# Attention and a routed expert layer on one core: row weights moved to GpSimd, loops written out, the order of the final additions changed

## The diff under test

The row weight is finished in attention: GpSimd forms the exponential of the second logit plus 1, raises it to the power of -1, and multiplies the eight exponentials by it and by a constant, and these products (each twice, 8 bytes) are scattered with the row. In the expert stage SyncE fetches for each row the 8 bytes of the block's own expert, and VectorE computes no weights. All loops with a counter on the device, in both stages, are written out. At the end GpSimd first gathers the rows of the lower position without adding, then adds `x1` by DMA, then adds the rows of the higher position.

```diff
         def passes(eng, step):
-            for it in range(PEELED):
+            for it in range(PASSES):
                 for n in range(SLOTS):
                     step(n, it)
-            with eng.Fori(PEELED, PASSES - 1) as it:
-                for n in range(SLOTS):
-                    step(n, it)
...
             def scatter(b, r):
+                pool.wait_ge(s_ex, b + 1)
+                pool.tensor_scalar(ex_sum[:, 0, :], ex[:, :, E + 1:E + 2].rearrange("p q k -> p (q k)"), 1.0, 1.0,
+                                   ALU.add, ALU.mult).then_inc(s_ex_sum, 1)
+                pool.wait_ge(s_ex_sum, b * 2 + 1)
+                pool.tensor_tensor(ex_sum[:, 1, :], ex_sum[:, 0, :], inverse[:, :], ALU.pow).then_inc(s_ex_sum, 1)
+                pool.wait_ge(s_ex_sum, b * 2 + 2)
+                if b >= 2:
+                    pool.wait_ge(s_scatter[r], 16 * TOP * QT * (b // 2))
+                for q in range(QT):
+                    last = pool.tensor_scalar(rows[:, r, q, ROW:FULL].bitcast(fp32).rearrange("p (e k) -> p e k", k=2),
+                                              ex[:, q, 0:E, None].to_broadcast([P, E, 2]),
+                                              ex_sum[:, 1, q:q + 1], Y_INV, ALU.mult, ALU.mult)
+                last.then_inc(s_weights, 1)
+                pool.wait_ge(s_weights, b + 1)
...
                 for q in range(QT):
-                    extra = rows[:, r, q, ROW:FULL].bitcast(fp32)
-                    act.activation(extra[:, 0:E], logits[:, q, :], ACT.Exp, bias=less_max[:, q:q + 1])
-                    last = act.activation(extra[:, E:2 * E], top[:, q, :], ACT.Exp, bias=less_max[:, q:q + 1])
+                    act.activation(ex[:, q, 0:E], logits[:, q, :], ACT.Exp, bias=less_max[:, q:q + 1])
+                    last = act.activation(ex[:, q, E:E + TOP], top[:, q, 0:TOP], ACT.Exp, bias=less_max[:, q:q + 1])
...
             def step(n, it):
                 b = it * BU + n
                 at = sp.value_load(row0[0:1, bass.ds(b, 1)], min_val=0, max_val=E * REGION - TB)
+                e = sp.value_load(eid[0:1, bass.ds(b, 1)], min_val=0, max_val=E - 1)
...
+                own = here[:, bass.ds(e * 2 + ROW // 2, 2)].rearrange("(q p) r -> p q r", p=P)
+                if b >= BU:
                     sp.wait_ge(s_ab, (b - BU + 1) * HC)
-                    sp.wait_ge(s_y_scale, b - BU + 1)
                 sp.dma_start_transpose(xs_both[:, n, :, :], tokens).then_inc(s_xr[n], 16)
-                sp.dma_start(x_extra[:, n, :, :].bitcast(u32), extra).then_inc(s_xe[n], 16)
+                if b >= BU:
+                    sp.wait_ge(s_y, b - BU + 1)
+                sp.dma_start(y_scale[:, n, :, :].bitcast(u32), own).then_inc(s_scale_in[n], 16)
...
-            own_rows(0)
+            def low_rows(i):
+                blocks_written(i, 0)
+                for t in range(i * PW, (i + 1) * PW):
+                    pool.indirect_dma_start(x1_sb[:, t, :], None, ys_d,
+                                            bass.IndirectOffsetOnAxis(ap=y_at[:, 0, t:t + 1], axis=0)
+                                            ).then_inc(s_low_in[i], 16)
+
+            def add_own(i):
+                pool.wait_ge(s_low_in[i], 16 * PW)
+                pool.dma_start(x1_sb[:, tiles(i), :], x1_t[:, tiles(i), :], accum_op=ALU.add).then_inc(s_x1_in[i], 16)
...
             for i in range(PARTS):
-                if i + 1 < PARTS:
-                    own_rows(i + 1)
-                add_rows(i, 0)
+                low_rows(i)
+                if i >= 1:
+                    add_own(i - 1)
+            add_own(PARTS - 1)
             for i in range(PARTS):
-                add_rows(i, 1)
+                add_high(i)
...
-            def row_weights(b, n, it):
-
-                dve.wait_ge(s_xe[n % BU], (it + n // BU) * 16 + 16)
...
-                e = dve.value_load(eid[0:1, bass.ds(b, 1)], min_val=0, max_val=E - 1)
-                extra = x_extra[:, n % BU, :, :]
-                dve.tensor_scalar(gate_sum[:, 0, :], extra[:, :, E + 1:E + 2].rearrange("p q k -> p (q k)"), 1.0, None,
-                                  ALU.add).then_inc(s_gate_sum, 1)
-                dve.wait_ge(s_gate_sum, b * 2 + 1)
-                dve.reciprocal(gate_sum[:, 1, :], gate_sum[:, 0, :]).then_inc(s_gate_sum, 1)
-                dve.wait_ge(s_gate_sum, b * 2 + 2)
-                dve.scalar_tensor_tensor(y_scale[:, n % BU, :],
-                                         extra[:, :, bass.ds(e, 1)].rearrange("p q k -> p (q k)"), Y_INV,
-                                         gate_sum[:, 1, :], ALU.mult, ALU.mult).then_inc(s_y_scale, 1)
...
-                    if hc == AHEAD - 1:
-                        row_weights(b, n, it)
```

More of the change, by code:

```diff
@@ L20 @@
 EXTRA = 32
+W_SCALE = 2.0 ** 8
+H_SCALE = 2.0 ** -5
+Y_INV = 1.0 / (W_SCALE * W_SCALE * H_SCALE)
 TB = 256
@@ L81, in attention @@
     PASSES = STEPS // SLOTS
-    PEELED = 2
     SUB_LAG = GROUPS + 2
@@ L95, in attention @@
     assert KT == 4 and QT == 2
-    FILLED, COUNTED, CONSTANTS = 7, 12, 18
+    FILLED, COUNTED, CONSTANTS = 8, 13, 19
     GATE_SCALE = 2.0 ** 8
@@ L165, in attention @@
         less_max = sb("less_max", [P, QT], fp32)
+        ex = sb("ex", [P, QT, E + TOP], fp32)
+        ex_sum = sb("ex_sum", [P, 2, QT], fp32)
+        inverse = sb("inverse", [P, QT], fp32)
         next_row = sb("next_row", [P, E], fp32)
@@ L285, in attention @@
         s_ex = sem("s_ex")
+        s_ex_sum = sem("s_ex_sum")
+        s_weights = sem("s_weights")
         s_pad = sem("s_pad")
@@ L300, in passes @@
         def passes(eng, step):
-            for it in range(PEELED):
+            for it in range(PASSES):
                 for n in range(SLOTS):
                     step(n, it)
-            with eng.Fori(PEELED, PASSES - 1) as it:
-                for n in range(SLOTS):
-                    step(n, it)
-            for n in range(SLOTS):
-                step(n, PASSES - 1)
             for n in range(DRAIN):
@@ L371, in one_pass @@
                     sp.dma_start(x_io[:, r, :, :], x_src[r]).then_inc(s_xin[r], 16)
-            with sp.Fori(1, PASSES) as it:
+            for it in range(1, PASSES):
                 one_pass(it)
@@ L401, in _ @@
             pool.memset(zero[:, :], 0.0).then_inc(s_const, 1)
+            pool.memset(inverse[:, :], -1.0).then_inc(s_const, 1)
             pool.wait_ge(s_const, FILLED)
@@ L462, in scatter @@
                 pool.wait_ge(s_rlo, b + 1)
-                pool.wait_ge(s_ex, b + 1)
                 for q in range(QT):
@@ L476, in pair @@
                         scatter(b - 1, (r + 1) % 2)
-            pair(0)
-            with pool.Fori(1, BLOCKS // 2) as it:
+            for it in range(BLOCKS // 2 + 1):
                 pair(it)
-            pair(BLOCKS // 2)
             for r in range(2):
@@ L660, in step @@
                     ranks(b - 3)
[L662 to L666, removed]
+            passes(pe, step)
         @block.scalar
@@ L709, in make_mask, with gate_weights @@
                                ).then_inc(s_mask, 1)
-            def gate_weights(b, r):
+            def gate_weights(b):
                 act.wait_ge(s_pick, b * 5 + 2)
@@ L716, in gate_weights @@
                 act.wait_ge(s_less_max, b + 1)
+                if not before_start(b - 1):
+                    act.wait_ge(s_weights, b)
                 for q in range(QT):
-                    extra = rows[:, r, q, ROW:FULL].bitcast(fp32)
-                    act.activation(extra[:, 0:E], logits[:, q, :], ACT.Exp, bias=less_max[:, q:q + 1])
-                    last = act.activation(extra[:, E:2 * E], top[:, q, :], ACT.Exp, bias=less_max[:, q:q + 1])
+                    act.activation(ex[:, q, 0:E], logits[:, q, :], ACT.Exp, bias=less_max[:, q:q + 1])
+                    last = act.activation(ex[:, q, E:E + TOP], top[:, q, 0:TOP], ACT.Exp, bias=less_max[:, q:q + 1])
                 last.then_inc(s_ex, 1)
@@ L751, in step @@
                 if g == 3 and alive(b - 3):
-                    gate_weights(b - 3, (n // GROUPS + 1) % 2)
+                    gate_weights(b - 3)
                 m = at - SUB_LAG
@@ L1099, in experts @@
     ROUND = 1.5 * 2.0 ** 23
-    W_SCALE = 2.0 ** 8
     A_INV = 1.0 / W_SCALE
-    H_SCALE = 2.0 ** -5
-    Y_INV = 1.0 / (W_SCALE * W_SCALE * H_SCALE)
     ROW = 2 * D
@@ L1121, in experts @@
         w_all = [sb(f"w_{h}", [P, E, 3, DC * H], fp16) for h in ("hi", "lo")]
-        x_extra = sb("x_extra", [P, BU, TBT, EXTRA // 2], fp32)
+        y_scale = sb("y_scale", [P, BU, TBT, 2], fp32)
         xs_both = sb("xs_both", [P, BU, 2 * DC, TB], fp16)
@@ L1135, in experts @@
         y_row = sb("y_row", [P, TOP, TILES], fp32)
-        gate_sum = sb("gate_sum", [P, 2, TBT], fp32)
-        y_scale = sb("y_scale", [P, BU, TBT], fp32)
         done_w = w_all[1][:, 0:E - 2, :, :].rearrange("p e k n -> p (e k n)").bitcast(fp32)
@@ L1152, in experts @@
         s_xr = [sem(f"b_xr{i}") for i in range(BU)]
```

(72 more changed lines are left out.)

## What the kernel has to compute

```python
q, k, v = h @ Wq.T, h @ Wk.T, h @ Wv.T            # h = layernorm(x)
attn = softmax(where(adj.T, q @ k.T, NEG), axis=1)
x = x + where(adj.T, attn, 0.0) @ v

h = layernorm(x)
weights, indices = top_k(h @ gate_w.T, 2)
weights = softmax(weights, axis=-1)
combine = zeros((N, 8)).at[arange(N)[:, None], indices].add(weights)
for e in range(8):
    y = (silu(h @ w1[e].T) * (h @ w3[e].T)) @ w2[e].T
    out = out + combine[:, e:e + 1] * y
x = x + out
```

## Where the time went without the edit

| what | before |
| --- | --- |
| median of three runs | 1343.78 us |
| the profiled execution: its time, its span | 1343.77 us, 1342.0 us |
| TensorE (PE) busy | 1239.9 us, 92% |
| VectorE (DVE) busy | 966.3 us, 72% |
| ScalarE (ACT) busy | 690.8 us, 51% |
| GpSimd (POOL) busy | 421.1 us, 31% |
| PE busy in 160 to 700 us (attention) | 540.00 us of 540 |
| DVE busy in 160 to 700 us | 515.49 us of 540 |
| PE busy in 870 to 1000 us (experts, GpSimd splitting) | 112.28 us of 130 |
| PE busy in 1000 to 1140 us (experts, GpSimd idle) | 138.21 us of 140 |

### Its profile

One profiled execution on the slowest core, in us unless ns is written; L12 is line 12 of the kernel. 1 busy time (PEld: TensorE's weight loads), 2 busy tenths in 40 slices (PEclk: granted clock), 3 DMA queues, 4 the chain that ended last, 5 costly groups with the idle time before them and its releaser, 6 DMA issues. The chain is left out here.

```text
span 1342.0 us, 31964 instructions
## 1 busy us (share of the span) xinstructions
PE 1239.9 (92%) x11308; PEld 1081.2 (81%) x11308; DVE 966.3 (72%) x1810; ACT 690.8 (51%) x1114; POOL 421.1 (31%) x302
## 2 busy tenths in 40 slices
PE   2899999999999999999999972889889999999997
PEld 1788888888888888888888761777778888888886
DVE  5889999999999999999999973444544443443443
ACT  2746666666666666666666642333334333343343
POOL 3500002220222022202220345899950000007886
PEclk9999999999999999999999995999999999999999
DMA  9601003111030030120300314545422212128887
GB/s 319 215 26 39 17 9 89 33 55 50 26 96 34 9 88 33 35 70 26 96 30 5 104 39 143 155 148 148 145 58 49 50 42 48 43 50 157 168 164 171
DMA packets 145052, 110.12 MB, mean 82 GB/s; under 512 B 57312, under 2 KB 138208, under 8 KB 144928
## 3 DMA queue, kind: packets, MB, share of 16 engines
q1 hardware_dynamic: 116320, 58.92, 16.4%
q0 software_dynamic: 16912, 38.02, 11.4%
q10 hardware_dynamic: 11696, 11.34, 2.5%
HBM read 58.06 MB, written 39.98 MB: 73 GB/s over the span
## 5 line engine op out<-in xcount | busy, mean ns | idle before, releaser
L1289 PE MATMUL ps_ab<-xs_both,w_hi 128*128 128x256 f16 x1872 | 326.1, 276 | 22.6 <-DVEq L1396 22.6
L585 PE MATMUL ps_out<-val_hi,p_hi 128*128 128x257 f16 x1024 | 281.9, 275 | 4.9 <-DVE x_io L869 4.1
L1401 DVE SCALAR_TENSOR_TENSOR ps_ab<-act_a,ps_ab 128x256 f32<-128x256 f32 x234 | 100.1, 428 | 257.4 <-ACT act_a L1359 257.2
L585 PE MATMUL ps_out<-val_hi,p_lo 128*128 128x257 f16 x1024 | 279.7, 273 | 0.0
L558 PE MATMUL ps_scores<-qT_hi,kT_lo 128*128 128x256 f16 x1024 | 279.1, 273 | 0.0
L558 PE MATMUL ps_scores<-qT_lo,kT_hi 128*128 128x256 f16 x1024 | 279.0, 272 | 0.0
L558 PE MATMUL ps_scores<-qT_hi,kT_hi 128*128 128x256 f16 x1024 | 279.0, 272 | 0.0
L585 PE MATMUL ps_out<-val_lo,p_hi 128*128 128x256 f16 x1024 | 278.3, 272 | 0.0
L1289 PE MATMUL ps_ab<-xs_both,w_lo 128*128 128x256 f16 x936 | 258.4, 276 | 0.0
L1359 ACT ACTIVATE act_a<-ps_ab 128x256 f32<-128x256 f32 x234 | 89.9, 384 | 306.9 <-PE ps_ab L1289 306.9
L759 ACT ACTIVATE e_sb<-t_sb,scales 128x1024 f32<-128x1024 f32 x128 | 147.2, 1150 | 154.9 <-DVE t_sb L1004 154.9
(11 more groups left out here) (181 smaller groups left out, 2059.7 us busy)
## 6 DMA issues: line engine op xcount, KB each, us to landing
stage<-in_adj SPq DMA_DIRECT2D x64, 256.0 KB, 5.3
stage<-in_w_t POOLq DMA_DIRECT2D x21, 768.0 KB, 5.0
ys_d<-zero SPq DMA_DIRECT2D x6, 1664.0 KB, 14.3
ys_d<-y_sb ACTq DMA_DIRECT2D x39, 256.0 KB
t_sb<-in_x SPq DMA_DIRECT2D x8, 512.0 KB, 7.9
x_io<-in_x SPq DMA_DIRECT2D x16, 256.0 KB, 3.0
x_d<-x_io SPq DMA_DIRECT2D x16, 256.0 KB, 2.2
w_lo<-x_d POOLq DMA_DIRECT2D x8, 512.0 KB, 5.6
```

Source lines behind the costliest of these rows:

```text
L585: last = pe.matmul(ps_o[q][:, 0:width], (p_hi, p_lo)[a][:, slot, s * QB + q * P:s * QB + (q + 1) * P], val[w][:, kt, 0:width], start=(g == ...
L1289: last = pe.matmul(ps_ab[hc % BU][:, i, :], w_all[w][:, bass.ds(e, 1), i, at:at + P].rearrange("p e n -> p (e n)"), xs_t[a][:, n % BU, c, ...
L1401: dve.scalar_tensor_tensor(hid[hc % BU], act_a[:, hc % BU, :], H_SCALE, ps_ab[hc % BU][:, 1, :], ALU.mult, ALU.mult).then_inc(s_hid, 1)
```

## Expected

TensorE was taken to set the experts' pace, with VectorE's row weights in its path during GpSimd's splitting. 25.8 us, less 4 for work in hand, plus as much for register reads, less about 1 for attention: 25 us, so 1319 us (1308 to 1332).

## Measured

New time over old: 0.9741, so faster.

The changed kernel took 1308.49 us (median of four runs, 1307.16 to 1310.21) against 1343.66 us before: 35.2 us less, a ratio of 0.9741 with a 95% interval of 0.9724 to 0.9758.

A forecast was written before the change was run, and what follows sets the result against it.

The forecast's parts named there:

- main cause: Expert stage while GpSimd splits weights: VectorE's row weights delay TensorE's next hidden rows; their excess over medians is 25.8 us.
- The step on the loops: Device loops: writing them out gives nothing where TensorE sets the pace.
- The step on the tail: End of kernel: GpSimd's 64 gathers, 129 us, move forward with the blocks and their length should hardly change.
- The step on TensorE's work in hand: Expert stage: TensorE has a little work in hand when a long operation begins, taking some 4 us off the gain.
- the register reads: VectorE in the expert stage: the reads ahead of the row weights go too, giving back as much as the 4 us.
- The feared loss: Tail: eight x1 additions by DMA cost 4 us more each, tail 32 us longer, kernel 1351 us; slower by over 0.2%: 0.05.
- Attention: New GpSimd operations run while TensorE is full; only those of the last block reach the path, for about 1 us.

## Afterwards

### Why the prediction was right, and where it was not

The forecast was 1319 us in a range of 1308 to 1332, 25 us faster; measured were 1308.49 us, 35.2 us faster. The main cause was named rightly and sized nearly so; the steps on the loops and on the tail failed, and they are what carried the time to the edge of the range. That it stayed inside, by 0.5 us, is luck; one of the four runs (1307.16) lies outside.

**Main cause: VectorE's row weights were held by GpSimd, and TensorE's next hidden rows queued behind them.** In the kernel before, the sum at 896.65 us took 2.61 us; the hidden product, ScalarE's high half of it and TensorE's matmuls at 900.66 follow in a chain, and TensorE had stood for 1.99 us by then. Shown as the cause: with the weights' sum, reciprocal and product put back into the changed kernel on constants that nobody fetches or reads, and with VectorE's register read of the block's expert ahead of them, it took 1335.99 us, 27.5 us more, and TensorE in 870 to 1000 us was busy for 112.04 us instead of 129.32, as in the kernel before (112.28). With three reciprocals of the same size and the same read it took 1310.96 us, and without the read 1308.42, the time of the changed kernel. What costs is therefore neither the work nor the fetch but two forms of operation that were held while GpSimd split weights: a sum of 0.17 us took up to 3.1 us, and all 42 sums and products over 0.3 us in three traces (up to 1000 us) end within 0.03 us of a GpSimd operation's end. The Trainium skill's page "SBUF — State Buffer", section "SBUF: two separate sides", says that VectorE and GpSimd take one pair of ports under an exclusive lock, for a whole instruction; by that rule, each hold lasts until GpSimd's instruction ends, and the trace agrees (2.94 us from 891.61 us, against a subtraction that ends at 894.53). The page names VectorE operations in a two-port mode or with two inputs from SBUF; the trace agrees for the product of two SBUF tiles and for the hidden product, which reads PSUM and took 411 to 430 ns in all 234 places. Whether the sum, which has one input, ran in a two-port mode, no run here shows.

**The step on TensorE's work in hand.** The forecast took the excess of the held operations, 25.8 us, took some 4 us off for work in hand and gave as much back for the register reads. The net was 25.8 us and measured were 27.5, so the size was near. But no row gave either of the two 4 us, and the measured terms are others, so that they cancel is partly luck. Without the read the operations were held for 29.4 us in total (16.9 + 25.0 us of busy time, less 39 times 0.159 and 0.161), and the experts took 16.3 us longer from first to last matmul than with reciprocals in their place (490.11 against 473.85 us). With the read they were held for 28.1 us, and the experts took 24.7 us longer (498.3 against 473.6). So, net of everything else, 13 us of the holds were covered without the read and 3 us with it; the read, with 20.9 us of idle time ahead of the 39 sums, probably spends the work in hand. With the held forms the read made 10.3 us (1325.67 to 1335.99), not 4. One loss stood in no term of the forecast, TensorE's lower clock behind the holds: with the read its 957 matmuls in 870 to 1000 us took 0.117 us each, against 0.110 in the changed kernel, about 6.5 us in all (an estimate; 2.7 without the read), at a mean granted clock of 0.96 (0.99 without the read, 1.00 in the changed kernel).

**The step on the loops failed.** The forecast said that writing the loops out gives nothing where TensorE sets the pace. With the loops put back alone the kernel took 1319.99 us, 11.5 us more than the changed kernel. TensorE is not full even while GpSimd is idle, in 1000 to 1140 us (138.21 of 140 us before, 137.58 with the loops, 139.93 without): with the loops it loses some 0.3 us at one place of each block. A block is 108 matmuls, so the 1247, 1241 and 1273 matmuls that started in these 140 us make periods of 12.12, 12.18 and 11.88 us, and 39 blocks of 0.30 us make 11.7 us. The loss stands behind TensorE's register read of the next block's expert, which took 541, 585 and 443 ns in the median (before, with the loops, without). ScalarE also loses time there, 1.56 us with the loops and 1.31 without from scaling the last block's result to the next silu; but in the block at 1036 us, with the loops, the hidden rows were ready 0.38 us before TensorE could use them, and its read took 587 ns (320 in a block without). So the traces point to that read; no run takes it out. Why the register read is longer beside the device loops stays open.

**The step on the tail failed by 2.7 us.** The forecast said that the length of GpSimd's additions hardly changes. With the old order put back alone the kernel took 1311.18 us. The 129 us that it counted as gathers begin with the load of `x1`; the first gather of the kernel before starts 5 us later, at 1212.37. A plain gather occupies GpSimd for 952 ns and one that adds for 1542, which the forecast had no row for, as the kernel before had only the second kind (1548 ns). That shortens GpSimd's part, from its first instruction to the end of its last gather, from 128.3 us with the old order to 122.2, enough for TensorE's last block to set the end. The feared loss, additions of `x1` by DMA that hold the queue, didn't come: each occupies GpSimd for 1455 ns at the median, where the plain loads of the kernel before took 1434.

**Attention** was forecast to cost 1 us for the last block; the first matmul of the experts came at 830.67 instead of 831.04 us. In five more kernels with the same attention it came at 831.68 to 833.25, so 1 us lies within the scatter. TensorE stayed at 540 of 540 us in 160 to 700 us under GpSimd's 29 us more.

The parts don't add up (27.5 + 11.5 + 2.7 = 41.7 against 35.2), perhaps because a block held by GpSimd loses little more to the loops. Any split of the 35.2 us is therefore one of several.

### What to carry to other kernels

A tiny operation with a median of 0.17 us and a maximum of 3.1 is a wait in disguise: lay the long ones beside the other engine's operations, and ask what queues behind them. Such an operation can also be put into a form that isn't held (the reciprocals cost nothing) instead of onto another engine. An engine that is busy for 98.7% of a stretch and should set the pace can still lose time at one place of each block, and 39 times 0.3 us are 11.7, so a small gap that repeats deserves a row too.

### What the runs showed of the hardware

- GpSimd's one-input operations held VectorE as its subtraction did: the sum at 890.29 us waited 1.08 us for a conversion that ended at 891.35. VectorE's reciprocals from SBUF to SBUF were never held, 117 of them within 153 to 168 ns. One sum passed beside GpSimd's conversion: it began at 977.98 us, 0.02 us after it, and took 0.16.
- A gather by GpSimd cost it 952 ns in the median when it wrote plainly and 1542 ns when it added, for the same 128 rows.
- In the kernel before, TensorE's granted clock over 870 to 1000 us was 0.96 in the mean. Behind the held block at 896 us a group of twelve matmuls took 2.56 us, where others take 1.31: the lower of the two levels, 1.2 GHz instead of 2.4, after TensorE had stood waiting for 1.99 us. In the changed kernel those waits are gone and the clock is 1.00 in that stretch.
